# ScalarE's scaling of a group's rows in one piece, its last exp behind the gate's logits, and two transposes ahead of xn's

### What does this kernel compute?

```python
x = x + attention(layernorm(x), ctx, ctx, mask)      # 16 heads of 16, softmax over 77 keys
xt = layernorm(x)
scores = softmax(xt @ gate_w.T)                      # 8 experts
top_vals, idx = top_k(scores, 2)
xs = xt[:, None, :] * weights[:, :, None]            # each row scaled for each of its two experts
h  = silu(xs @ w1[e].T + b1[e])
y  = sum over the two experts of (h @ w2[e].T + b2[e]) * (xs @ w3[e].T + b3[e])
z  = (silu(xt @ sw1.T) * (xt @ sw2.T)) @ sw3.T
x  = x + y + z
```

### What does the change do?

In step s, ScalarE scales all four tiles of group s - 2 directly behind the first exp, where it did one tile at each of four places between the copies of probabilities. It takes the exp of the last tile directly behind the copy of the gate's logits, ahead of the last copy of the third tile's probabilities and of the rounding of xn, behind which it stood. TensorE makes the last two transposes of the third tile's probabilities ahead of the wait for the gate's logits and of the eight transposes of xn, no longer behind them. No instruction is added or dropped.

```diff
@@ ScalarE, step(s, ffn, att, front)
                 if att:
                     exp_tile(s, 0)
                     if behind:
-                        scale_rows(s - 2, (0,))
-                    probT_tile(s, 0, (0,))
-                    if behind:
-                        scale_rows(s - 2, (1,))
-                    probT_tile(s, 0, (1, 2))
+                        scale_rows(s - 2, (0, 1, 2, 3))
+                    probT_tile(s, 0)
                     exp_tile(s, 1)
-                    if behind:
-                        scale_rows(s - 2, (2,))
-                    probT_tile(s, 1, (0,))
-                    if behind:
-                        scale_rows(s - 2, (3,))
-                    probT_tile(s, 1, (1, 2))
+                    probT_tile(s, 1)
...
                 if ffn:
                     gate_out(s - 1)
                 if att:
+                    exp_tile(s, 3)
                     probT_tile(s, 2, (2,))
                 if front:
                     q_done.wait(act, s)
                     high(s + 1, xnT, GB, xnT_done, xnT_hi)
-                if att:
-                    exp_tile(s, 3)
                 if ffn:
                     etop_exp(s - 1)
@@ TensorE, step(s, ffn, att, front)
                     gate_logits(g)
                 elif att:
                     pick_values(3, GB)
+                if att:
+                    probs_T(s, 2, (2,))
                 if front:
                     xn_ok.wait(pe, s + 1)
                     if ffn:
...
                     transpose4(xn, GB, xnT_done)
                 if att:
-                    probs_T(s, 2, (2,))
                     probs_V(s, 2)
```

### What did one profiled run look like?

One profiled execution on the slowest core, in us unless ns is written; L12 is line 12 of the kernel. 1 busy time (PEld: TensorE's weight loads), 2 busy tenths in 40 slices (PEclk: granted clock), 3 DMA queues, 4 the chain that ended last, 5 costly groups with the idle time before them and its releaser, 6 DMA issues.

```text
span 663.3 us, 13550 instructions
## 1 busy us (share of the span) xinstructions
PE 607.2 (92%) x4000; PEld 537.8 (81%) x4000; DVE 488.9 (74%) x1180; ACT 309.6 (47%) x631; POOL 225.2 (34%) x337
## 2 busy tenths in 40 slices
PE   5799999999999999996889989999999999999994
PEld 3599888888889888895778777888888888878884
DVE  4975878787777878773557667788888788856665
ACT  2244556657575748474664343334344333422221
POOL 3019020716152525361328302444444444430000
PEclk9798999999999899997989989999999999999999
DMA  7101222423232313156696775333333333338984
GB/s 258 32 2 32 65 96 64 148 77 141 84 129 85 131 55 124 56 161 221 225 351 214 277 258 201 100 98 105 105 100 96 98 112 98 97 125 283 318 285 147
DMA packets 58793, 93.74 MB, mean 141 GB/s; under 512 B 5768, under 2 KB 48008, under 8 KB 56424
## 3 DMA queue, kind: packets, MB, share of 16 engines
q1 hardware_dynamic: 50784, 72.55, 33.5%
q0 software_dynamic: 7136, 19.96, 8.3%
q10 hardware_dynamic: 808, 0.42, 0.3%
HBM read 54.09 MB, written 38.83 MB: 140 GB/s over the span
## 4 chain that ended last, share of the span: by engine, by line
PE 48%; DVE 16%; DMA 14%; ACT 9%; issue 8%; POOL 3%; SPq 1%; DVEq 0%; POOLq 0%; ACTq 0%
PE ps L1360 33%; PE ps L1437 6%; DMA ys_scratch<-ye,yidx 6%; DMA xs<-xs_scratch 4%; PE ps L1426 3%; DVE prob L1009 3%; DMA w_raw<-in_w 2%; ACT xn L714 2%; DVE st L909 2%; DVE mx L1002 2%; PE ps L1634 1%; PE ps L1353 1%; PE ps L1386 1%; DVE attnT L925 1%; DVE gf L1216 1%
## 5 line engine op out<-in xcount | busy, mean ns | idle before, releaser
L1360 PE MATMUL ps<-we_sb,xsT 128*128 x426 | 110.4, 394 | 0.0
L680 POOL DMA_INDIRECT ys_scratch<-ye,yidx x71 | 69.6, 980 | 110.0 <-DMA ys_scratch<-ye,yidx 81.5
L1360 PE MATMUL ps<-x2t_sb,sw_sb 128*128 (+1 forms) x384 | 96.8, 403 | 4.8 <-DMA x2t_sb<-x2t_scratch 4.8
L1360 PEld LDWEIGHTS ps<-x2t_sb,sw_sb 128*128 128x128 f32 x384 | 72.7, 196 | 19.1 <-issue 5.0
L1360 PEld LDWEIGHTS ps<-we_sb,xsT 128*128 128x128 f32 x426 | 75.2, 188 | 12.4
L1437 PE MATMUL ps<-vblk,probT 128*128 128x102 f32 x640 | 79.6, 280 | 0.0
L1437 PEld LDWEIGHTS ps<-vblk,probT 128*128 128x128 f32 x640 | 77.6, 197 | 1.4
L872 ACT ACTIVATE hT<-ps 128x256 fp32r<-128x256 f32 x71 | 27.3, 384 | 106.1 <-PE ps L1657 106.1
L707 ACT ACTIVATE probT<-ps 128x512 f32<-128x512 f32 (+1 forms) x96 | 47.3, 520 | 62.0 <-PE ps L1426 61.8
L624 POOL DMA_INDIRECT xs_scratch<-scaled,posi x64 | 66.5, 1039 | 23.7 <-issue 16.8
L1360 PE MATMUL ps<-kbd,qT 128*128 128x308 f32 (+2 forms) x384 | 68.4, 324 | 1.4 <-DVE prob L1009 0.9
(11 more groups left out here) (154 smaller groups left out, 1032.5 us busy)
## 6 DMA issues: line engine op xcount, KB each, us to landing
xs<-xs_scratch SPq DMA_DIRECT2D x71, 130.0 KB, 2.1
x2t_scratch<-x2T SPq DMA_DIRECT2D x8, 1024.0 KB
x2t_sb<-x2t_scratch SPq DMA_DIRECT2D x8, 1024.0 KB
xa<-in_x SPq DMA_DIRECT2D x8, 512.0 KB, 4.0
xr<-in_x SPq DMA_DIRECT2D x8, 512.0 KB, 4.8
x_scratch<-x SPq DMA_DIRECT2D x8, 512.0 KB, 3.2
x_sb<-x_scratch SPq DMA_DIRECT2D x8, 512.0 KB, 5.6
w_raw<-in_w SPq DMA_DIRECT2D x8, 512.0 KB, 4.4
```

What stands on the lines that cost most here:

```text
L680: pool.indirect_dma_start(ys_d, bass.IndirectOffsetOnAxis(yidx[:, j:j + 1], 0), ye[:, j, :], None).then_inc(y_out[j].sem, 16)
L1360: ins = nc.tensor.matmul(o, lhsT(a), rhs(b), start=first and n == 0, stop=last and n == len(PASSES) - 1, **kw)
```

### How long did it take before?

| what | value |
|---|---|
| time, median of 3 runs | 668.56 us (668.32 to 668.81) |
| the profiled execution | 665.46 us, its span 663.3 us |
| TensorE (PE) busy | 607.2 us, 92% of the span |
| VectorE (DVE) busy | 488.9 us, 74% |
| ScalarE (ACT) busy | 309.6 us, 47% |
| GpSimd (POOL) busy | 225.2 us, 34% |
| mean granted TensorE clock | 0.977 of full speed |

### What was predicted before the run?

TensorE was taken to bound the attention steps, though it waits for ScalarE inside each full step. Six full steps (3.5 us), the step without feed-forward (0.4) and the last (0.5) sum to 4.4 us off 668.6: 664.2 us, between 662.8 and 666.4.

### Did it help?

Change in run time: -1.1%.

The changed kernel takes 660.57 us (median of 4 runs, 658.65 to 662.51) against 668.44 us before (4 runs, 667.23 to 668.81): 7.9 us less, a ratio of 0.9885 with a 95% interval of 0.9851 to 0.992. It is faster by more than forecast, and outside the range that was given. In a later session of runs the gain was 5.8 us (the last experiment but one), so the size of the first figure has itself to be explained.

A forecast was written before the change was run, and what follows sets the result against it.

The forecast's parts named there:

- the saving of a full step: From xn's transposes to the probabilities' transposes on TensorE: these start at about 195.05 instead of 195.64, 0.58 us a step.
- the step without the feed-forward part: The one attention step lacking feed-forward work, beside six full steps: counted as saving about 0.4 us.
- The last step: A 0.80 us scaling piece lies on the chain to the store of x2T, no xn beside it: 0.5 us saved.
- Nothing in the diff moves the transposes of xn: In the step shown, xn's normalisation waits 0.78 us for GpSimd's factors, so its eight transposes still end near 192.85.
- The scaling's gain is swallowed in a full step: Scaling in one piece shortens the road to x1's normalisation, but in most steps xn's normalisation waits for GpSimd anyway.
- The exp is ready in time: Last exp, behind the gate's copy: can start at 191.51 us after VectorE's last subtraction and ends before 193.
- The way to the other side: Exp waits for a subtraction later than 191.51; q's product slips 0.3 us a step; 670.5 us; chance of slower 0.05.

The follow-up runs named there:

- the last experiment but one: The whole change run again on another chip against the kernel before: 659.25 us (6 runs) against 665.07 us (11 runs), ratio 0.9918.

### Why was the prediction right on the way and wrong on the amount?

It forecast a gain of 4.4 us (to 664.2 us, between 662.8 and 666.4); measured were 7.9 us (668.44 to 660.57) and, when the whole change was run again in a later session, 5.8 us (665.07 to 659.25). Of the 3.5 us missing from the forecast in the first session, two terms that were sized too small make up 1.6: the saving of a full step (0.58 us forecast, 0.79 measured, six times) and that of the step without the feed-forward part (0.4 forecast, 0.78 measured). The last step takes 0.1 back, and the cause of the other 2.0 us stays open.

The main cause of the outcome is the place of two transposes in TensorE's queue. With these alone moved, the kernel took 658.98 us against 666.29 us, and a full step at full clock 33.68 to 33.80 us in place of 34.47 to 34.56 us, which is all that the whole change brings to a step (33.70 us). The copy of these two transposes had held up ScalarE's rounding of xn and its last exp, for which TensorE then waited.

Point by point:

- *Nothing in the diff moves the transposes of xn; only what stands behind them gets shorter.* Right for the step as shown. In two steps at full clock they start 24.36 us behind the step's first scores both before (132.86 to 157.22) and after (166.12 to 190.48).
- *The scaling's gain is swallowed in a full step; in the last step it counts 0.5 us.* Right. With the scaling alone in one piece a step still took 34.46 to 34.48 us: TensorE's wait for x1's normalisation fell to 0.22 us, and its wait for the gate's logits rose from 0.63 to 1.27. In the last step, the store of x2T that the shared expert waits for starts 20.53 to 20.54 us behind the first scores in the three traces with the scaling in one piece, and 21.16 to 21.25 us in the five without: 0.63 us sooner. The step as a whole got shorter by 0.66 us with the scaling alone, and by 0.38 and 0.67 us in the two traces of the whole change, since the transfers behind that store differ in length.
- *A full step saves 0.58 us.* This is the term that was mis-sized. It is 0.79 us. The sum put TensorE's products with the values behind the printed end of the eight transposes of xn, 1.06 us behind their start. But the products start 0.90 us after that start (190.48 to 191.38 in the changed kernel), so 0.16 us were charged for what overlaps. The same stretch of TensorE's timeline before:

```profile
157.22 1.06 PE L1353 MATMUL ps<-cst,xn 128*128 128x128 f32 x8 [0.63 <-ACT lgs L738]
158.12 0.38 PE L1426 MATMUL ps<-cst,prob 128*128 128x128 f32 x2
158.34 2.38 PE L1437 MATMUL ps<-vblk,probT 128*128 128x102 f32 x20
161.07 1.09 PE L1426 MATMUL ps<-cst,prob 128*128 128x128 f32 x8 [0.35 <-ACT prob L699]
161.92 1.65 PE L1360 MATMUL ps<-xnT,wq_sb 128*128 128x512 f32 x6
```

In the changed kernel the same rows, without the two transposes, start at 190.48, 191.38, 193.59 and 194.38. Read start to start: from xn's transposes to the products 1.12 us before and 0.90 after, from there to the probabilities' transposes 2.73 and 2.21, from there to the products for q 0.85 and 0.79: 0.22 + 0.52 + 0.06 = 0.80 us. The forecast's 0.58 lacks the 0.16 and that last 0.06. A printed wait of 0.35 us for the exp thus cost 0.52. The Trainium skill, "Perfetto Trace Analysis", section "Tensor Engine Instruction (MATMUL, LD_WEIGHTS)", says that the profiler computes the end of a TensorE instruction from its size and does not observe it; this trace agrees, as the products start 0.16 us ahead of the transposes' printed end.
- *The step without the feed-forward part saves about 0.4 us.* Also too small: at full clock it went from 34.84 us (in the trace with the scaling alone, which leaves this step as it was) to 34.06, by 0.78 us, as a full step does.
- *The exp is ready in time because it stands right behind the gate's copy.* It is ready in the changed kernel (it ends at 191.45, and TensorE reaches for it at 193.59), but it did not have to be moved for that. With the exp alone moved the step took 33.89 to 34.03 us, 0.5 to 0.6 us less; with the transposes alone 33.68 to 33.80. The two overlap: the copy of the two transposes made ScalarE stand 1.47 us, and rounding and exp stood behind it. Once the transposes came early the exp was ready without being moved.
- *The way to the other side (a late subtraction holds up the exp, then the product for q)* did not come: the last subtraction ended at 189.99 in the changed step, ahead of the logits' copy, which ended at 190.33.

At equal clock the parts make 6 x 0.79 + 0.78 + 0.38 = 5.9 us, which the later session's 5.8 us (interval 3.9 to 7.0) matches. Where the 2 us come from that the first session had beyond that, the runs do not settle. Another session had such a surplus too: the exp and the transposes moved without the scaling gained 8.6 us (interval 8.0 to 11.4), where the steps of that trace account for 5.6, and the transposes alone 7.3 (6.1 to 10.1), where they account for 5.2. The kernel before had medians of 668.44, 666.29 and 665.07 us in three sessions, and single runs from 662.53 to 668.89 us in one of them. A part of such spread is visible in the traces: a step in which the granted clock falls is longer by 1.1 us (35.62 before) to 1.7 us (35.40 after), and how many steps do so differs between two executions of the same kernel (the whole change: three full steps in one trace, one in the other). The part behind the steps, which the change leaves alone, differs as well: 357.22 us in one trace of the whole change and 354.62 in the other. That the 2 us are spread of this kind is argued, not shown. A rival stands beside it, that the moves also make the clock fall less often: in the session with the larger gains the mean granted clock of the runs was 0.9795 before, 0.9832 with exp and transposes moved and 0.9815 with the transposes alone. In the later session, without a surplus, it was 0.982 both before and with the whole change. The range that was given allowed nothing for either.

### What carries over to other kernels?

An instruction that fills a wait can be worth more than its own length if another engine's queue stands behind its result: look at which copy waits for it, and at what is written behind that copy. Price a wait on TensorE from start to start of its neighbours, not by the printed ends and the idle time. And when a gain of one per cent is read from few runs, compare steps at equal clock in the two traces before the difference of the medians is explained.

### What did the runs show of the hardware?

The granted clock fell in the middle of steps in which TensorE is busy for some 95% (33.71 of 35.22 us). The timeline of TensorE in the changed kernel, in the step of 35.22 us:

```profile
154.60 0.44 PE L1417 MATMUL ps<-cst,prob 128*128 128x128 f32 x2 [0.60 <-ACT probT L707]
155.28 1.94 PE L1344 MATMUL ps<-cst,xn 128*128 128x128 f32 x8 [0.24 <-ACT lgs L738]
157.01 3.06 PE L1428 MATMUL ps<-vblk,probT 128*128 128x102 f32 x20
159.90 1.04 PE L1417 MATMUL ps<-cst,prob 128*128 128x128 f32 x8
```

And the granted clock in the same kernel, in stretches of 2 us (behind the length stand busy time and number of instructions of PE, PEld, DVE, ACT and POOL, then the granted clock, DMA share and GB/s):

```profile
152.00:154.00 2.00, 2.00 (x19) 1.91 (x17) 2.00 (x5) 2.00 (x5) 2.00 (x1) 1.00 0.69 291
154.00:156.00 2.00, 1.16 (x7) 0.95 (x7) 1.49 (x9) 2.00 (x5) 1.02 (x5) 0.75 0.87 312
156.00:158.00 2.00, 2.00 (x11) 2.00 (x10) 1.90 (x14) 1.77 (x5) 1.70 (x2) 0.50 0.72 250
158.00:160.00 2.00, 2.00 (x18) 2.00 (x17) 0.58 (x1) 0.00 (x0) 1.39 (x3) 0.89 0.23 85
```

Ahead of the fall TensorE stood 0.60 and 0.24 us at the gate; then the clock is at its lower level (0.50, 1.2 GHz of 2.4), the eight transposes take 1.94 us in place of 1.06 and the products 3.06 in place of 2.38, and from 160 to 162 us it is back at 1.00. The same stands, with the same lengths, are in the neighbouring steps (0.60 and 0.24 us at 189.80 and 190.48) without a fall: so the standing alone does not decide it. The Trainium skill, "TensorE: Matmul & The Clock Gate", section "What's actually happening", says that the window in which the chip watches activity runs freely and does not start anew with a kernel, and that the point where the clock rises therefore varies. The falls here vary between two traces of the whole change too, three full steps in one and one in the other; that the reason is the same is not shown.

The length of the standing does go with the falls. The longer standing of 1.27 us with the scaling alone was followed by a fall in two of its six full steps (35.56 and 35.54 us), and with the two transposes alone, where TensorE stood 0.24 us in five of the six, none fell. Over all eight traces, the clock fell at the gate in 9 of the 23 full steps in which TensorE stands there for about 0.60 and 0.24 us or for 1.27, and in 1 of the 25 in which it stands for 0.24 us or for some 0.64. The change moves steps from the second kind to the first: with the scaling in one piece all six full steps stand the longer time, without it only the first. What that costs a run on the whole is not shown, as the medians with and without the scaling were 659.25 and 659.36 us in one session.
